# Placing the steps that finish an attention unit in earlier groups of the next unit

### What is the reference?

```python
attn = softmax(einsum('bhqd,bhkd->bhqk', q, k) * scale)
y = einsum('bhqk,bhkd->bhqd', attn, v)
vn = v / maximum(norm(v, axis=-1, keepdims=True), L2_EPS)
y = y - sum(y * vn, axis=-1, keepdims=True) * vn      # the correction
x = x + layernorm(y @ Wo.T)                           # then the feed-forward layer
```

### Which lines change?

In the order of PE, the dot products of the last unit go from group 7 to 5 and its row sums from group 12 to 9. In the order of DVE, the correction goes from group 9 to 7, its subtraction from 11 to 8, the two halves of the reciprocals from 16 and 18 to 12 and 14, and the division from 20 to 16. The copy, the product and the joins stay at groups 2, 3 and 4 to 5. No instruction is added, removed or changed, and the last unit, which is finished after the loops, is as before.

```diff
--- VectorE
                 if 4 <= g <= 5:
                     join(u - 1, g - 4)
-                if g == 9:
+                if g == 7:
                     correct(u - 1)
-                if g == 11:
+                if g == 8:
                     subtract(u - 1)
-                if g == 16:
+                if g == 12:
                     invert(u - 1, 0)
-                if g == 18:
+                if g == 14:
                     invert(u - 1, 1)
-                if g == 20:
+                if g == 16:
                     divide(u - 1)
--- TensorE
             if 1 <= u < NU:
-                if g == 7:
+                if g == 5:
                     dots(u - 1)
-                if g == 12:
+                if g == 9:
                     row_sums(u - 1)
             if n >= 2:
                 values(n - 2)
```

More of the change, by code:

```diff
@@ L710, in vector @@
                     join(u - 1, g - 4)
-                if g == 9:
+                if g == 7:
                     correct(u - 1)
-                if g == 11:
+                if g == 8:
                     subtract(u - 1)
+                if g == 12:
+                    invert(u - 1, 0)
+                if g == 14:
+                    invert(u - 1, 1)
                 if g == 16:
-                    invert(u - 1, 0)
-                if g == 18:
-                    invert(u - 1, 1)
-                if g == 20:
                     divide(u - 1)
```

### What did one profiled run look like?

The page is one execution under the profiler, slowest core; times in us unless marked ns, Lnnn a source line. Parts: engine busy times, 40 slices in busy tenths (PEclk is TensorE's granted clock), DMA queues, the critical chain, the costliest instruction groups (busy, mean ns, idle before and its releaser), DMA issues.

```text
span 2777.9 us, 38012 instructions; the slowest of 8 cores (2767.0 to 2777.9 us)
## 1 busy us (share of the span) xinstructions
PE 2647.1 (95%) x12298; PEld 1135.5 (41%) x12298; DVE 1445.7 (52%) x2068; ACT 1441.2 (52%) x1510; POOL 126.5 (5%) x243
## 2 busy tenths in 40 slices
PE   6788888899999999999999999999999999999998
PEld 2333333344333333333333334544444444444443
DVE  3666666665588888888888886720000000000013
ACT  3555555545899999999999993420000000000012
POOL 1000000000000000000000000000000000000000
PEclk9899999999999999999999999999999999999999
DMA  8233333444000011111101004354334343465435
GB/s 134 35 60 62 61 61 61 76 77 89 26 5 8 13 20 20 27 20 25 26 12 25 5 1 137 121 104 76 67 70 75 63 76 65 81 126 99 75 63 197
DMA packets 46269, 169.87 MB, mean 61 GB/s; under 512 B 5416, under 2 KB 9512, under 8 KB 41840
## 3 DMA queue, kind: packets, MB, share of 16 engines
q0 software_dynamic: 34272, 125.47, 26.9%
q1 hardware_dynamic: 11808, 41.99, 4.2%
HBM read 271.92 MB, written 20.97 MB: 105 GB/s over the span
## 4 chain that ended last, share of the span: by engine, by line
PE 79%; ACT 8%; issue 4%; DVE 4%; DMA 4%; DVEq 0%; ACTq 0%; POOL 0%; POOLq 0%; SPq 0%
PE S L1149 15%; PE yps L1164 13%; PE ops L1315 11%; PE gup L1279 11%; PE gup L1265 10%; ACT P L949 4%; PE accp L1119 4%; PE accp L1094 3%; PE wop L1200 3%; PE accp L1069 3%; DMA xt<-xT 3%; ACT xsq L837 1%; DVE kc L534 1%; PE ssp L1035 1%; ACT ksq L872 1%
## 5 line engine op out<-in xcount | busy, mean ns | idle before, releaser
L949 ACT ACTIVATE P<-S 128x1536 bf16<-128x1536 f32 (+1 forms) x704 | 929.7, 1437 | 19.6 <-PE S L1149 9.9
L661 DVE TENSOR_TENSOR accs<-accs,P 128x1536 f16<-128x1536 f16 (+1 forms) x640 | 591.1, 924 | 124.5 <-ACT P L949 116.4
L1149 PE MATMUL S<-qth,KT_sb 128*128 128x512 bf16 x2048 | 556.1, 378 | 14.9 <-ACT P L949 5.5
L1164 PE MATMUL yps<-P,V_sb 128*128 128x512 bf16 x2048 | 557.1, 379 | 0.2
L794 DVE TENSOR_TENSOR hid<-sg,gup 128x512 bf16<-128x512 bf16 x86 | 59.0, 688 | 571.1 <-PE gup L1283 571.1
L996 ACT ACTIVATE sg<-gup 128x512 bf16<-128x512 f32 x86 | 51.3, 597 | 581.1 <-PE gup L1272 581.1
L1265 PE MATMUL gup<-xn2T,wg 128*128 128x512 bf16 x1376 | 311.0, 379 | 1.3 <-DVE hid L794 1.3
L1279 PE MATMUL gup<-xn2T,wu 128*128 128x512 bf16 x1376 | 310.8, 379 | 0.0
L1315 PE MATMUL ops<-wdc,hid 128*128 128x512 bf16 x1376 | 302.4, 379 | 0.0
L1164 PEld LDWEIGHTS yps<-P,V_sb 128*128 128x128 bf16 x2048 | 198.9, 97 | 241.7 <-issue 2.5
L1149 PEld LDWEIGHTS S<-qth,KT_sb 128*128 128x128 bf16 x2048 | 160.3, 96 | 335.7 <-issue 235.4
(11 more groups left out here) (175 smaller groups left out, 1928.4 us busy)
## 6 DMA issues: line engine op xcount, KB each, us to landing
xt<-xT POOLq DMA_DIRECT2D x62, 512.0 KB, 6.2
wg<-wg_r POOLq DMA_DIRECT2D x43, 512.0 KB, 6.1
wu<-wu_r POOLq DMA_DIRECT2D x43, 512.0 KB, 8.1
wdc<-wd_r POOLq DMA_DIRECT2D x40, 512.0 KB, 5.2
wq<-wq_h POOLq DMA_DIRECT2D x16, 512.0 KB, 6.4
wo<-woT POOLq DMA_DIRECT2D x16, 512.0 KB, 5.3
xr<-x_my SPq DMA_DIRECT2D x8, 1024.0 KB, 6.8
x2d<-x SPq DMA_DIRECT2D x8, 1024.0 KB, 4.7
```

The source lines that it names most:

```text
L661: v.tensor_tensor(a[:, 0:w], a[:, 0:w], P_sb[n % NP][:, 0:w], ALU.add).then_inc(add_done, 1)
L949: a.activation(P_sb[n % NP][:, 0:w], S_ps[n % 2][:, 0:w], AF.Exp, scale=SCALE, bias=SHIFT).then_inc(e_done, 1)
L1149: mm = te.matmul(S_ps[n % 2][:, j * 512:(j + 1) * 512], KT_sb[:, kvh * NT + kt * 128:kvh * NT + (kt + 1) * 128], qth[h % 2][:, qb * 512:(q ...
L1164: mm = te.matmul(yps[u % 2][:, :], V_sb[:, kvh * NT + kt * 128:kvh * NT + (kt + 1) * 128], P_sb[n % NP][:, j * 512:(j + 1) * 512], start=( ...
```

### What were the times without the change?

| | |
|---|---|
| time, median of 3 runs | 2779.81 us (2779.34 to 3184.28) |
| the profiled execution: time, and span of its slowest core | 2779.71 us, 2777.9 us |
| spans of the 8 cores | 2767.0 to 2777.9 us |
| granted PE clock, mean of a core | 0.990 to 0.992 |
| busy: PE, DVE, ACT, PE weight loads | 2647.1 (95%), 1445.7 (52%), 1441.2 (52%), 1135.5 us (41%) |
| attention, from the first to the last start of the values' matmuls | 723.2 to 1671.1 us |

### Faster or slower?

Change in run time: +2.6%.

The changed kernel takes 2851.88 us (median of 4 runs, 2851.02 to 2852.54) against 2780.79 us before (median of 4): ratio 1.0257, 95% interval 1.0237 to 1.0277, slower by 71 us. In every comparison here the ratio leaves out runs that the chip disturbed, while medians and ranges are over all runs. The spans of the 8 cores rose together (2835.5 to 2850.7 us), and the granted clock is as before (0.990 to 0.993 a core).

The account below looks back on a forecast made before the run. ScalarE's exponentials set the pace, bounding a gain by 19.6 us idle; losses of 1.45 and 1.17 us over 31 units make 81 us, about 2861 us. Predicted 2859 us, range 2838 to 2872.

Parts of the forecast that it names:

- ScalarE sets the pace in attention, and a stop of it is not won back: Attention: exponentials busy 929.7 us, idle 19.6 us, which bounds any gain; nothing later wins back a stop of ScalarE.
- two score buffers: Attention: TensorE runs in order only two score buffers ahead; a TensorE wait longer than that lead stops ScalarE.
- The dot products at group 5 wait for the product, which kept its place: Group 5: product ends at 1025.62, scores are issued by about 1024.57, so TensorE waits; loss 1.45 us a unit.
- The row sums at group 9 wait for the correction, which has only two groups of lead instead of three: Group 9: correction ends 1.58 us after the scores start; group 11's exponential at 4.87 against 3.70; loss 1.17 us.
- The second loss might be absorbed: Rival: only the product wait costs, 31 x 1.45 = 45 us, time 2825 us; chance of within 2% 0.13.
- Moving the reciprocals takes no wait off ScalarE's path: VectorE's order: moving the reciprocals gains nothing, since ScalarE ran on through them.
- 2.62 us a unit, 81 us in all: Sum of both losses over 31 units: 31 x 2.62 = 81 us, or about 2861 us.
- the step from a VectorE result to the matmul that reads it: Before dot products and row sums: 0.23 us from VectorE result to weight load; dot products at 1025.95, row sums at 1.91.
- No work is removed: Whole change: no work is removed; what moves is where TensorE waits.
- the prediction set the exponentials of the kernel before: Kernel before: group 6's exponential at about 1026.38; group 11's at 2.69 + 1.01 = 3.70 after group 9's scores start.

### Why was the prediction right, and where its sum was too large?

The time forecast, 2859 us within 2838 to 2872, holds the measured 2851.88 us, and its mechanism was the right one. **The main cause of the slowdown:** TensorE, which issues in order, now reaches the dot products and the row sums about 1 us before VectorE has made what they read; the scores queued behind them come late, and ScalarE, which sets the pace of attention, stands idle. ScalarE's idle time ahead of its exponentials rose from 19.6 to 87.1 us; with 3.7 us more busy time that is 71.2 us, and the kernel became 71 us slower.

Point by point:

- *ScalarE sets the pace in attention, and a stop of it is not won back.* Right. Before, its exponentials were busy some 930 us of the 949 us between their first and last start, and all but 3.7 us of the loss is new idle time. The lead that the prediction gave TensorE, two score buffers, was worth less than 0.1 us: the exponential of a full group began at most 1.08 us behind its scores, and it takes 1.01 us with ScalarE waiting.
- *The dot products at group 5 wait for the product, which kept its place.* Right. TensorE waited 32.9 us for it, in 31 units. With this move alone the kernel was 1.31% slower, with 56.5 us of ScalarE idle.
- *The row sums at group 9 wait for the correction, which has only two groups of lead instead of three.* Right. TensorE waited 32.4 us, 31 times. With the dot products put back and the rest of the change kept, the kernel was 1.13% slower.
- *The second loss might be absorbed* (the rival, at 2825 us). It wasn't: the two moves cost 1.31% and 1.13% alone, 2.44% together, against 2.57% (2.37% to 2.77%) measured for both.
- *Moving the reciprocals takes no wait off ScalarE's path.* Right. With all of VectorE's new order kept and TensorE's two steps one group later, the ratio was 0.9993 (0.9983 to 1.0003): no loss, and no gain clear of noise either.
- *2.62 us a unit, 81 us in all.* Too large: 71.2 us over 31 units is 2.30 us. The mis-sized term is the step from a VectorE result to the matmul that reads it. The prediction took 0.33 us: 0.23 us up to the weight load and 0.10 us for the load. With TensorE standing and waiting, the product ended at 1079.03 and the matmul began at 1079.17, 0.14 us; after the correction it was 0.26 us (1085.57 to 1085.83), because the load came 0.22 us after the result, as forecast, but the matmul only 0.04 us after the load. That is 0.19 + 0.07 = 0.26 of the 0.32 us too much.
- *No work is removed.* True, but the prediction put at nothing what leaving the old place gives back. In the kernel before, the scores behind group 7 already came late, by the dot products that stood there:

```profile
1025.26 0.81 PE L1149 MATMUL S<-qth,KT_sb 128*128 128x512 bf16 x3
...
1026.60 0.81 PE L1149 MATMUL S<-qth,KT_sb 128*128 128x512 bf16 x3
...
1027.25 0.38 PE L1170 MATMUL yps<-prod,onesb 128*128 128x512 bf16 x1
...
1028.11 0.81 PE L1149 MATMUL S<-qth,KT_sb 128*128 128x512 bf16 x3
```

Scores start 1.34 us apart, but 1.51 us across the dot products, and ScalarE's exponentials of groups 7 and 8 start 1.50 us apart (median of the units) where those of groups 1 to 7 start 1.33 us apart. The profile shows this as longer exponentials and not as idle time. In the changed kernel the step from group 7 to 8 is 1.33 us: 0.17 us a unit came back. Against that, the prediction set the exponentials of the kernel before about 0.1 us too late in all, which made the loss look smaller. With these three terms the 0.32 us are accounted for.

The Trainium skill states that matmuls start and end in program order (page "TensorE: Matmul & The Clock Gate", Part 3 on packing small matmuls, "The mechanism"). The trace agrees: the values' matmuls behind the waiting dot products began only 0.22 us after those did (1079.17, 1079.39), though the exponential that they read had ended at 1077.17.

How sharp the edge is can be read from the periods. A group takes ScalarE about 1.34 us, and TensorE idled 1.05 and 1.03 us for the missing results. One group more on either side was enough: the two steps one group later on TensorE, or their inputs one group sooner on VectorE with the steps kept early, both brought the time back (ratios 0.9993 and 0.9994). For the row sums it was only just enough. Group 10 has two key tiles instead of three, so TensorE comes to them sooner there, and with both steps one group later they still began 0.26 us after the correction ended, the same step as with TensorE waiting.

### What carries over to other kernels?

On an engine that issues in order, a side step belongs where its input is already finished when the engine gets there; a place further forward gains nothing where the engine that sets the pace never waited for that step. Before moving one, read two times from the timeline: when its input ends, and when the engine would reach the new place. If the engine gets there first, it waits for about the difference, once per repetition, and so does everything behind the step. Then read how much work the pacing engine has in stock, because only that much is hidden: here it was less than 0.1 us, and waits of 32.9 and 29.0 us in all, each move made alone, cost about 36 and 31 us. Move producer and consumer together or leave both.

### What did the runs show of the hardware?

The weight load of a waiting matmul did not run ahead of the wait. In the code the wait stands ahead of the call that makes both the load and the matmul. The matrix of ones was in place from the start, yet after 1.51 us without any load its load for the dot products began at 1079.14, after the product and only 0.03 us before its matmul is shown to begin. In the same unit, a load that had nothing to wait for began 0.21 us before its matmul (the values, 1080.47 and 1080.68).

From a VectorE result to the TensorE matmul that waited for it, two steps of the same kind took different times: in all 31 units of the changed kernel 0.14 to 0.15 us behind the product and 0.25 to 0.26 us behind the correction. The row sums' code waits for two counters and the dot products' code for one; whether that makes the difference was not tried.
